# Seventy bf16 products of ones between the last sample's products on TensorE

### What does this kernel compute?

```python
x = _L0_cond_ref(x, ...)   # normalise, softmax router, top 2 of 8 experts (256 -> 1024 -> 256), added to x
# L1, adapter (A = 64) and layer norm over channels
hidden = gelu(einsum('bsd,ad->bsa', x, down_W) + down_b)
hidden = einsum('bsa,boa->bso', hidden, expert_W[idx]) + ... + domain_emb[idx]
x = einsum('bsa,da->bsd', hidden, up_W) + up_b + x
x = (x - mu) * rsqrt(var + LN_EPS) * ln_gamma + ln_beta
# L2: rotate channel pairs by theta and phi
# L3: norms over the whole sample (S and D together)
out = silu(scale * _layer_norm(x, gamma, beta) + shift)
out = out @ W_in + b_in
out = silu(scale * _layer_norm(out, gamma, beta) + shift)
out = out @ W_out + b_out
return out + x
```

### What was edited?

`fill(n)` puts `n` products of a 128x128 bf16 tile of ones with the same ones, read 4 times over (512 columns), on TensorE. They write bank 0 of PSUM, which nothing reads afterwards, and they wait for and signal nothing. They are issued for the last sample (`B - 1`) alone, at six half steps: 14 before `turn_x1` and before `into` of sample 6, 7 behind `down`, 13 behind `out_of` of sample 6, 12 behind `turn_x3`, 8 behind `into`, and 16 ahead of `out_of`.

```diff
+            def fill(n):
+
+                def work(b):
+                    if b == B - 1:
+                        for _ in range(n):
+                            pe.matmul(ps[0][:], ones[:], ones[:].unsqueeze(1).to_broadcast([P, 4, P]), start=True,
+                                      stop=True)
+                return work
+
             turn_rows(0)
             for s in range(HALVES):
...
-                at(s, (out_of, 15), (sample_mean(1, "m2_done", "mm2_done"), 12), (into, 11),
-                   (sample_mean(0, "x3_done", "m_done"), 8), (turn_x3, 8), (up, 5), (down, 4), (turn_x1, 3),
-                   (fold, 1))
+                at(s, (out_of, 15), (fill(16), 14), (sample_mean(1, "m2_done", "mm2_done"), 12), (into, 11),
+                   (fill(8), 11), (fill(12), 10), (fill(13), 7), (sample_mean(0, "x3_done", "m_done"), 8), (turn_x3, 8),
+                   (up, 5), (down, 4), (fill(7), 4), (turn_x1, 3), (fold, 1), (fill(14), 2))
```

### Where does the old version spend its time?

The page is one execution under the profiler, slowest core; times in us unless marked ns, Lnnn a source line. Parts: engine busy times, 40 slices in busy tenths (PEclk is TensorE's granted clock), DMA queues, the critical chain, the costliest instruction groups (busy, mean ns, idle before and its releaser), DMA issues.

```text
span 473.1 us, 8025 instructions
## 1 busy us (share of the span) xinstructions
PE 394.3 (83%) x2458; PEld 347.6 (73%) x2458; DVE 206.0 (44%) x705; ACT 177.6 (38%) x499; POOL 141.2 (30%) x204
## 2 busy tenths in 40 slices
PE   0574453599999998999999999999999999995543
PEld 0544341599999997899898898899899799883332
DVE  3757987011111112244454363373272382474642
ACT  1473521142332424236425525345444453432310
POOL 1795100323223322242242242333224233112110
PEclk9999567699999999999999999999999999996657
DMA  8995125365455356436346345354364345002000
GB/s 294 421 420 201 46 89 188 114 213 211 151 195 204 139 214 202 152 139 241 127 146 213 125 172 170 134 202 168 115 225 173 111 158 210 35 12 78 1 22 22
DMA packets 16022, 76.31 MB, mean 161 GB/s; under 512 B 3309, under 2 KB 3502, under 8 KB 9454
## 3 DMA queue, kind: packets, MB, share of 16 engines
q1 hardware_dynamic: 11374, 62.80, 36.1%
q0 software_dynamic: 4320, 12.33, 7.1%
q10 hardware_dynamic: 288, 0.69, 0.5%
HBM read 66.50 MB, written 9.31 MB: 160 GB/s over the span
## 4 chain that ended last, share of the span: by engine, by line
PE 71%; DVE 15%; DMA 5%; issue 3%; ACT 3%; POOL 2%; SPq 0%; POOLq 0%; ACTq 0%; DVEq 0%
PE ps L798 29%; PE ps L819 27%; PE ps L667 4%; PE ps L838 3%; DMA late<-returned 3%; PE ps L846 3%; PE ps L861 2%; PE ps L869 2%; DVE b_bc L1082 2%; DMA ints<-in_ints 1%; POOL late L413 1%; DVE b_bc L1077 1%; DMA xt<-tokens,row_of 1%; PE ps L730 1%; PE ps L829 1%
## 5 line engine op out<-in xcount | busy, mean ns | idle before, releaser
L798 PEld LDWEIGHTS ps<-xt_t,w_e 128*128 128x128 f32 x1248 | 145.8, 194 | 5.7 <-issue 2.7
L798 PE MATMUL ps<-xt_t,w_e 128*128 128x128 f32 x1248 | 148.1, 277 | 1.1 <-DVE xt_t L1186 1.1
L614 ACT ACTIVATE hid_t<-ps,b_col 128x128 f32<-128x128 f32 x312 | 89.3, 368 | 154.0 <-PE ps L798 154.0
L819 PE MATMUL ps<-w_sb,hid_t 128*128 x624 | 141.8, 380 | 1.1 <-issue 0.7
L819 PEld LDWEIGHTS ps<-w_sb,hid_t 128*128 128x128 f32 x624 | 115.6, 190 | 16.9 <-issue 2.7
L471 POOL DMA_INDIRECT returned<-y_sb,row_of x39 | 39.1, 1003 | 113.7 <-DVE y_sb L1196 113.7
L466 POOL DMA_INDIRECT xt<-tokens,row_of x39 | 39.4, 1010 | 105.1 <-PE ps L667 104.3
L1186 DVE COPY xt_t<-ps 128x256 f32<-128x256 f32 x39 | 16.5, 424 | 112.1 <-PE ps L667 112.1
L1196 DVE TENSOR_TENSOR y_sb<-ps,b_bc 128x256 f32<-128x256 f32 x39 | 16.5, 424 | 79.7 <-PE ps L819 79.5
L667 PE MATMUL ps<-head,late 128*128 128x128 f32 (+1 forms) x104 | 17.9, 307 | 10.0 <-POOL late L413 4.4
L838 PE MATMUL ps<-late,lay 128*128 128x256 f32 x64 | 18.9, 448 | 7.1 <-ACT late L626 7.1
(11 more groups left out here) (208 smaller groups left out, 414.8 us busy)
## 6 DMA issues: line engine op xcount, KB each, us to landing
w_e<-in_w SPq DMA_DIRECT2D x39, 1024.0 KB, 4.8
w_sb<-in_w SPq DMA_DIRECT2D x8, 1024.0 KB, 22.9
late<-returned SPq DMA_DIRECT2D x8, 512.0 KB, 6.2
x_sb<-in_x SPq DMA_DIRECT2D x4, 512.0 KB, 8.2
tokens<-late POOLq DMA_DIRECT2D x4, 512.0 KB, 2.9
out_y<-late SPq DMA_DIRECT2D x8, 256.0 KB, 3.1
lay<-in_lay SPq DMA_DIRECT2D x1, 1088.0 KB
late<-in_tw SPq DMA_DIRECT2D x1, 1024.0 KB, 8.7
```

The source lines that it names most:

```text
L614: act.activation(hid_t[:, j % 2, c], ps[(HB * j + f) % 3][:, n * P:(n + 1) * P], ACT.Relu, bias=b1_col[:, j % 2, c:c + 1]).then_inc(sm["re ...
L798: ins = pe.matmul(ps[part_no % 3][:, c * P:(c + 1) * P], w1_e[:, j % 2, k, n * P:(n + 1) * P], xt_t[:, j % 2, k], start=k == 0, stop=k == ...
L819: ins = pe.matmul(ps[4][:, 0:D], hid_t[:, j % 2, c], w2_sb[:, ds(e, 1), c, :], start=c == 0, stop=c == FC - 1)
```

### How fast was the old version?

| | before |
|---|---|
| time, median of 3 runs | 472.78 us (472.49 to 474.54) |
| profiled execution: time, span | 474.81 us, 473.1 us |
| PE busy | 394.3 us, 83% of the span |
| DVE, ACT, POOL busy | 206.0, 177.6, 141.2 us |
| mean granted clock of TensorE | 0.924 |
| share of the chain that ended last: PE, DVE, ACT, POOL | 71%, 15%, 3%, 2% |

### What did the forecast say?

The prediction took one chain through the last two samples, with TensorE at half clock, as the bound. Savings of 5.7 + 2.0 + 0.5 = 8.2 us, less 0.8, gave 472.8 - 7.4 = 465.4 us, range 463.6 to 469.5 us.

### Did it help?

The kernel now needs 1.0% less time.

| | before | after |
|---|---|---|
| time, median of 4 runs each | 473.16 us (472.49 to 474.54) | 468.39 us (467.97 to 469.19) |
| ratio, 95% interval | | 0.9897 (0.987 to 0.9925) |
| profiled execution: time, span | 474.81 us, 473.1 us | 469.19 us, 467.5 us |
| mean granted clock | 0.924 | 0.952 |

The kernel became faster by 4.8 us, 1.0%. With six more runs of after and eleven of before, in a later comparison, it was 467.25 against 473.46 us, ratio 0.9868 (0.9832 to 0.9905), 6.2 us.

The account below looks back on a forecast made before the run.

Parts of the forecast that it names:

- The main cause: Chain through the last two samples: fillers in six idle stretches should keep TensorE at 2.4 GHz instead of 1.2 GHz.
- The four groups that the forecast priced: Fillers of 14, 7, 12 and 16: at most 3.3, 1.7, 2.8, 3.8 us, against gaps of 3.77, 1.90, 3.28, 4.27 us.
- The slower end of the forecast: Clock falls before the first group or fillers don't hold it; four groups overrun their gaps, 482.7 us; slower had chance 0.06.
- the gaps would not shrink with a faster TensorE: Idle stretches of the last two samples: set by VectorE, ScalarE and GpSimd, so fillers fit with 0.2 to 0.5 us spare.
- the sum of 8.2 us: Chain through the last two samples: 5.7 us on into and out_of, 2.0 on down and up, 0.5 on mean products.
- 0.8 us were taken off: Allowance on the chain's gain for a product that starts late or a piece at low clock: 0.8 us.
- The savings on `down` and the three means: About 1.0 us on down, from 1.97 us, and some 0.5 us together on three tiny mean products.
- `into` of sample 6, put at 1.89 us: Sample 6's eight-instruction product into: back at 2.4 GHz, it gives back 1.89 us on the chain.
- `into` and the last `out_of` of sample 7, put at 1.89 us each: Sample 7's two eight-instruction products: 1.89 us given back on each at 2.4 GHz.
- `up`, put at about 1.0 us: Product up on the chain through the last two samples: falls from 2.08 us, giving back about 1.0 us.

### Why was the prediction right, and where it was too large?

The forecast was 465.4 us with a range of 463.6 to 469.5 us; 468.39 us lies inside it, 3.0 us above the middle. Names used below: each sample runs through turn, `down`, `up`, turn, mean, `into`, mean and `out_of` on TensorE; `into` and `out_of` have eight instructions each. The tail is the stretch from the last turn ahead of the first filler to the end. Sample 7 is the last one.

**The main cause, as forecast.** The 70 added products, the fillers, keep TensorE's clock at 2.4 GHz in all but some 3 us of the last 41 us, and the products there, which are on the chain that sets the end, take about half the time. With the 70 fillers, `into` of either sample and the last `out_of` took 1.99 us in place of 3.78 us, at a granted clock of 1.00 in place of 0.50, and the tail took 40.75 us in place of 47.81. With the same 70 products cut to 2 columns the kernel took 473.82 against 473.94 us and all these products 3.78 us again. It is the work in the idle stretches that pays, and nothing else of the change. The Trainium skill, page "TensorE: Matmul & The Clock Gate", section "Part 1: The HAM clock gate (the "warmup" mystery)", says that the slow clock is the default state and that activity lifts it; these runs agree, 1.99 us with the work there and 3.78 us without.

**The four groups that the forecast priced fit.** One filler was put at 0.21 to 0.24 us; 14 took 3.19 us, 0.23 each. Ahead of both `into` products, `up` and the last `out_of`, rests of 0.28 to 1.35 us were left. The slower end of the forecast, with fillers at half clock overrunning their gaps to 482.7 us, did not come.

**The step that failed in one place: the gaps would not shrink with a faster TensorE.** The 13 fillers between sample 6's `out_of` and sample 7's mean were not priced. The gap there was 3.57 us in the kernel before; with only the first 14 fillers kept it was 2.33 us. With `up` faster, TensorE had to wait for ScalarE ahead of `out_of`, 1.51 us in place of 0.33, and that rest was taken from the gap behind: the two together stayed at 3.8 to 3.9 us. The 13 fillers took 3.15 us and overran. With six more fillers ahead of that `out_of`, so that it ran at full clock, the 13 fit, and 1.01 us of rest was left behind them.

**The step that was mis-sized: the sum of 8.2 us.** It added up what the products of one trace of before would save if they went from half to full clock; then 0.8 us were taken off. The tail gained 7.06 us against that trace, 1.1 us less than the sum; that this is near the 7.4 us left after the 0.8 is in part luck, as those were put down to no particular place. The savings on `down` and the three means came out, 1.48 us against 1.5. Three terms were too large:

- `into` of sample 6, put at 1.89 us: it gave 1.61 us from the last turn to VectorE's next step on sample 6. The product took 1.99 us, 0.1 more than the sum had; and VectorE was still adding up sample 7's answers, whose DMA landed at 433.46 us, and began at 435.28 us, 0.2 us after ScalarE was done.
- `into` and the last `out_of` of sample 7, put at 1.89 us each: with 1.99 us each they gave 1.79 and 1.77 us.
- `up`, put at about 1.0 us: `up` itself was 0.95 us faster, but from its start to the next mean the gain was 0.41 us. TensorE had nothing to do for 1.51 us ahead of sample 6's `out_of`, the clock fell, and that product took 3.54 us. With the 13 fillers behind it TensorE was only free 0.56 us after the mean's input was ready. With the clock held there by six more fillers that mean came 0.3 us sooner, but the tail was only 0.1 to 0.2 us shorter, as VectorE's step behind the mean then met other work.

**The time before, taken from one trace.** In a second trace of the same kernel the clock came back for some 3 us and the tail took 46.64 us, not 47.81. So the gain in the tail is 5.9 to 7.2 us, depending on which pair of traces is compared. The Trainium skill, page "TensorE: Matmul & The Clock Gate", section "Part 1: The HAM clock gate (the "warmup" mystery)", says that the chip's measuring of activity does not start anew with the kernel, so that the point of change moves from run to run; the two tails of before fit that, with `down` at 1.97 and 1.25 us, though no run shows that this is what made them differ.

**What is left open.** The two comparisons gave 4.8 us (interval 3.5 to 6.2 us, as 0.9925 and 0.987 of 473.16 us) and 6.2 us (4.5 to 8.0 us). The smaller lies below the gain of the tail, but its interval reaches 5.9 us; two kernels with the same or slightly more fillers at other places, with tails of 40.53 and 40.55 us, gained 6.2 and 5.7 us. The start of the tail was 425.0 to 425.4 us in three traces without working fillers and 424.7 to 426.9 us in five with them. That is 0.9 us later on average in the five (426.12 against 425.22 us). The difference lies wholly ahead of the first tile's second expert product, in the first 101 us and over 320 us before the first filler: it started at 98.15 us on average in the three and at 99.20 us in the five, and from there to the tail it took 326.5 to 327.5 us and 326.4 to 327.8 us. The DMA that brings the first tile's rows took 4.6 to 4.8 us in the three and in one of the five, and 5.3 to 5.9 us in the other four. The number of instructions does not seem to be the reason, since 70 products of 2 columns left the time where it was (ratio 0.9974 to 1.0017). Single runs of before lie between 470.4 and 477.6 us, and the later runs were on three chips. Whether the start was longer by chance in the five, the runs do not settle.

### What carries over to other kernels?

Where a chain of small products alternates with other engines, look at the granted clock beside the durations: products at twice their time in the full stretch, with rests of 2 to 4 us between them, can be had back, for the most part, by independent products that end before each rest does. Give a filler group less time than its gap, with the gap as it is once the products ahead of it are fast: a rest can move from behind a product to ahead of it. Count the gain only as far as the engine behind takes it up at once; here 7.1 us of the 8.2 us came through. Take the state before from more than one trace when the clock is what changes, since it alone moved the tail by 1.2 us.

### What did the runs show of the hardware?

The clock may fall at a rest of 1.5 us, and may hold over a longer one. In the three traces with working fillers but none ahead of sample 6's `out_of`, that product came behind 1.51 us of rest and ran slow (3.54, 3.45 and 3.47 us), while `up`, without its filler group, ran at full clock (1.13 us) behind 1.90 us. With fillers in that rest of 1.51 us, in two traces, the product took 1.99 us. So the rest matters, but its length alone does not tell the clock of the product behind it.

Short products do not hold the clock up: 14 of 2 columns each took 0.49 us together, and the product behind them took 3.78 us, after a further rest of 3.44 us.
